# The low-rank matmuls of the FFN's first projections, issued once per tile in four row groups

## What was changed

For tiles from the sixth on, the rank-2 matmuls of half 0 are no longer issued at the end of half 0. All four (w1 and w3, halves 0 and 1) are issued at the end of half 1, with contraction rows at 0, 32, 64 and 96 of the array. The weights' rows and the small operand are stored a second time 64 rows further down; VectorE writes the operand's columns in two instructions in place of one.

```diff
--- before.py
+++ after.py
@@ -463,6 +463,13 @@
                 mm.then_inc(p_a2, 1)
 
             h.wait_ge(d_a2, 16)
+            def lowrank_q(t, hf_, row):
+                u1, u3 = at[("Q1", t, hf_)], at[("Q3", t, hf_)]
+                h.matmul(bank(u1)[:], qring[row:row + 2, t % QS, 16 * 128:17 * 128],
+                         xa[row:row + 2, hf_ * N:(hf_ + 1) * N], start=False, stop=True).then_inc(p_unit, 1)
+                h.matmul(bank(u3)[:], qring[row + 32:row + 34, t % QS, 17 * 128:18 * 128],
+                         xa[row + 32:row + 34, hf_ * N:(hf_ + 1) * N], start=False, stop=True).then_inc(p_unit, 1)
+
             pending = []
             for k, (t, hf_) in enumerate(q_order):
                 h.wait_ge(d_wq[t % QS], 16 * (t // QS + 1))
@@ -478,10 +485,12 @@
                 for kc in range(KDF):
                     h.matmul(bank(u3)[:], qring[:, t % QS, (KDF + kc) * 128:(KDF + kc + 1) * 128],
                              xf[:, kc, hf_ * N:(hf_ + 1) * N], start=(kc == 0), stop=False)
-                h.matmul(bank(u1)[:], qring[0:2, t % QS, 16 * 128:17 * 128],
-                         xa[0:2, hf_ * N:(hf_ + 1) * N], start=False, stop=True).then_inc(p_unit, 1)
-                h.matmul(bank(u3)[:], qring[32:34, t % QS, 17 * 128:18 * 128],
-                         xa[32:34, hf_ * N:(hf_ + 1) * N], start=False, stop=True).then_inc(p_unit, 1)
+
+                if t < QS:
+                    lowrank_q(t, hf_, 0)
+                elif hf_:
+                    lowrank_q(t, 0, 0)
+                    lowrank_q(t, 1, 64)
                 if k == 1:
                     transpose_x(6)
                 if k == 3:
@@ -841,9 +850,14 @@
                 settle()
                 if t == 4:
                     h.wait_ge(p_unit, at[("TA", 0)] + 1)
-                h.tensor_scalar(xab[:, t % 4, 0:2, 0:2],
-                                asum[:, 1, :].rearrange("p (c r) -> p c r", r=2), rstd[:, 0, c], -0.5,
-                                op0=ALU.mult, op1=ALU.mult).then_inc(v_xa, 1)
+                for i in range(2):
+                    o = h.tensor_scalar(xab[:, t % 4, 2 * i:2 * i + 2, 0:2],
+                                        asum[:, 1, :].rearrange("p (c r) -> p c r", r=2), rstd[:, 0, c], -0.5,
+                                        op0=ALU.mult, op1=ALU.mult)
+                    if i == 0:
+                        o.then_inc(v_step, 1)
+                        settle()
+                o.then_inc(v_xa, 1)
 
 
             for k in range(N_D):
@@ -1123,8 +1137,9 @@
     w13_h = np.zeros((IT, 128, W13B), dtype=f)
     w13_h[:, :, 0:8 * 128] = tiles(L0_ffn_w1q[flat], IT, KDF)
     w13_h[:, :, 8 * 128:16 * 128] = tiles(L0_ffn_w3q[flat], IT, KDF)
-    w13_h[:, 0:2, 16 * 128:17 * 128] = L0_ffn_b1[flat].reshape(IT, 128, 2).transpose(0, 2, 1)
-    w13_h[:, 32:34, 17 * 128:18 * 128] = L0_ffn_b3[flat].reshape(IT, 128, 2).transpose(0, 2, 1)
+    for row in (0, 64):
+        w13_h[:, row:row + 2, 16 * 128:17 * 128] = L0_ffn_b1[flat].reshape(IT, 128, 2).transpose(0, 2, 1)
+        w13_h[:, row + 32:row + 34, 17 * 128:18 * 128] = L0_ffn_b3[flat].reshape(IT, 128, 2).transpose(0, 2, 1)
 
     def blocks(w, k):
```

## The program it belongs to

```python
def _qlora_linear(x, wq, A, B):
    w = jnp.tile(wq, (1, 4))
    base = x @ w.T
    lora = x @ A.T @ B.T
    return base + lora * LORA_SCALING
gate = jax.nn.silu(_qlora_linear(x, w1q, a1, b1))
up = _qlora_linear(x, w3q, a3, b3)
return _qlora_linear(gate * up, w2q, a2, b2)

x = _layernorm(x + _L0_attn_ref(x, L0_attn_w_gate, L0_attn_w_up, L0_attn_w_down), axis=-1)
x = _layernorm(x + _L0_ffn_ref(x, ...), axis=-1)
```

## Where the time went without the edit

| | |
|---|---|
| time, median of 3 | 4756.72 us (4756.35 to 4757.09) |
| profiled execution: its time, its span | 4753.74 us, 4752.2 us |
| TensorE matmul busy | 4598.0 us, 97% of the span |
| VectorE, ScalarE busy | 37%, 24% |
| chain of waits: TensorE; L475, L479, L481 | 85%; 7%, 6%, 1% |
| L481 and L483, 172 matmuls each, busy | 66.4 and 66.3 us |

### Its profile

One profiled execution on the slowest core, in us unless ns is written; L12 is line 12 of the kernel. 1 busy time (PEld: TensorE's weight loads), 2 busy tenths in 40 slices (PEclk: granted clock), 3 DMA queues, 4 the chain that ended last, 5 costly groups with the idle time before them and its releaser, 6 DMA issues.

```text
span 4752.2 us, 55989 instructions; the slowest of 8 cores (4747.2 to 4752.2 us)
## 1 busy us (share of the span) xinstructions
PE 4598.0 (97%) x21328; PEld 2044.4 (43%) x21328; DVE 1756.6 (37%) x2714; ACT 1131.4 (24%) x1082; POOL 207.4 (4%) x392
## 2 busy tenths in 40 slices
PE   6999999999999999999998999999997999999997
PEld 2444444444444444444443444444443344444443
DVE  0111111111189979981123212104665432233113
ACT  0111111111198868860000000000111211111113
POOL 0000000000000000000000000000000000000000
PEclk9999999999999999999999999999998999999999
DMA  8766666666755575555559889767886544445547
GB/s 143 148 131 137 128 134 131 142 137 134 187 126 120 112 196 120 112 124 118 117 139 245 221 205 236 173 150 162 169 174 151 116 75 75 75 75 86 137 76 193
DMA packets 251895, 668.90 MB, mean 141 GB/s; under 512 B 27120, under 2 KB 68080, under 8 KB 218352
## 3 DMA queue, kind: packets, MB, share of 16 engines
q0 software_dynamic: 58800, 353.83, 43.5%
q1 hardware_dynamic: 164032, 238.61, 16.8%
q10 hardware_dynamic: 28800, 72.89, 4.2%
HBM read 867.52 MB, written 151.52 MB: 214 GB/s over the span
## 4 chain that ended last, share of the span: by engine, by line
PE 85%; DMA 7%; DVE 5%; issue 1%; ACT 0%; SPq 0%; DVEq 0%; another core or an unknown queue 0%; POOL 0%; ACTq 0%; POOLq 0%
PE bank L409 26%; PE bank L370 24%; PE bank L392 20%; PE bank L475 7%; PE bank L479 6%; DMA qin<-qscr 2%; DVE jd L678 2%; PE bank L481 1%; PE bank L357 1%; DMA tok<-ktok 1%; DVE djunk L883 1%; DMA sin<-sscr 1%; DMA xtb<-xT 1%; DMA ar<-a 1%; DMA wring<-w 1%
## 5 line engine op out<-in xcount | busy, mean ns | idle before, releaser
L392 PE MATMUL bank<-xtb,wring 128*128 128x512 bf16 x5504 | 1197.3, 381 | 23.6 <-DVE qo L752 23.6
L370 PE MATMUL bank<-xtb,wring 128*128 128x512 bf16 x5248 | 1135.5, 380 | 6.3 <-DMA wring<-wg 6.3
L392 PEld LDWEIGHTS bank<-xtb,wring 128*128 128x128 bf16 x5504 | 540.2, 98 | 680.9 <-issue 37.7
L370 PEld LDWEIGHTS bank<-xtb,wring 128*128 128x128 bf16 x5248 | 514.1, 98 | 627.7 <-issue 10.2
L556 ACT ACTIVATE ja<-tok,thr 128x6272 int8<-128x6272 f16 x120 | 663.0, 5525 | 192.5 <-DMA tok<-ktok 89.8
L678 DVE TENSOR_SCALAR_CACHE_REDUCE jd<-tok,thr 128x4736 uint8<-128x4736 f16 x120 | 616.8, 5140 | 47.9 <-DMA tok<-ktok 47.7
L409 PE MATMUL bank<-wring,pc 128*128 128x512 bf16 x2048 | 449.0, 382 | 6.4 <-DMA wring<-wd 6.4
L409 PE MATMUL bank<-wring,pb 128*128 128x512 bf16 x2048 | 442.2, 379 | 0.0
L661 DVE CAST sst<-gs 128x512 bf16<-128x512 f32 x172 | 74.7, 434 | 976.3 <-ACT gs L527 964.1
L573 ACT ACTIVATE ajunk<-ro 128x512 bf16<-128x512 f32 x64 | 40.4, 632 | 1530.9 <-DVE ro L872 1530.9
L479 PE MATMUL bank<-xf,qring 128*128 128x512 bf16 x1376 | 326.7, 380 | 5.8 <-ACT xf L590 5.8
(11 more groups left out here) (111 smaller groups left out, 1946.3 us busy)
## 6 DMA issues: line engine op xcount, KB each, us to landing
wring<-wg POOLq DMA_DIRECT2D x86, 1024.0 KB, 10.0
wring<-wu POOLq DMA_DIRECT2D x86, 1024.0 KB, 8.7
wring<-wd POOLq DMA_DIRECT2D x80, 1024.0 KB, 13.6
qring<-w POOLq DMA_DIRECT2D x86, 576.0 KB, 6.5
rscr<-ro ACTq DMA_DIRECT2D x192, 256.0 KB, 8.5
rin<-rscr SPq DMA_DIRECT2D x128, 256.0 KB, 11.7
sscr<-sst SPq DMA_DIRECT2D x86, 256.0 KB, 9.4
kscr<-kst SPq DMA_DIRECT2D x86, 256.0 KB, 9.7
```

The costliest lines, as they stand in the source:

```text
L370: mm = h.matmul(bank(u)[:], wring[:, w % 4, kc * 128:(kc + 1) * 128], xtb[:, kc, hf_ * N:(hf_ + 1) * N], start=(kc == 0), stop=(kc == KC - 1))
L392: mm = h.matmul(bank(u)[:], wring[:, w % 4, kc * 128:(kc + 1) * 128], xtb[:, kc, hf_ * N:(hf_ + 1) * N], start=(kc == 0), stop=(kc == KC - 1))
```

## Forecast, written ahead of the run

TensorE was taken to bound the FFN's first projections, without waiting; 4756.7 - 32 (pairs) + 2 (products standing alone) + 1.4 (queued drains) + 2 (second write) = 4730 us, with 4721 to 4742 us in 8 of 10 cases.

## Measured

Change in run time: -0.59%.

The changed kernel takes 4729.98 us (median of 5 runs), the kernel before 4756.72 us; the ratio is 0.9941 with a 95% interval of 0.9929 to 0.9953, so 0.59% faster (0.47 to 0.71%). Executions in which the cores of a die ran at a lower clock throughout are left out of the ratios, and of the medians given for the experiments. The profiled execution took 4729.25 us, and its slowest core spans 4727.7 us.

A forecast was written before the change was run, and what follows sets the result against it.

The forecast's parts named there:

- The main cause: FFN's first projections: in 81 tiles two pairs of two-row matmuls become one group of four, removing 32 us.
- The price of a pair: First projections: a pair of two-row matmuls costs 0.40 us, its slot and the changes to row groups and back.
- Its 32 us: First projections: the saving of 81 x 0.40 us, all on the path.
- four row groups fill one slot: End of a first-projection tile: four row groups take one 0.32 us slot, as four column groups do.
- the result for two pairs: First projections: two pairs one after the other would still leave about 4747 us.
- Some 20 of the second projection's rank-2 products: Between full matmuls: about 20 products now stand alone, each paying its own change, 0.1 us each, 2 us given back.
- Releasing half 0 half a tile later: First projections: half 0's drain ends 1.93 us after the group starts, far ahead of its bank's next use 3.5 us on.
- The second write of the small operand: Eight token tiles where TensorE partly idles: an added VectorE step costs 0.2 us each, 2 us given back.
- The two drains that queue at the stage's end: End of the first projections: only there do two drains queue, some 1.4 us given back.

## Looking back

### Why the prediction was right

The forecast was 4730 us, 4721 to 4742; the kernel took 4729.98 us. The main cause is as named: in the FFN's first projections half of the 162 interruptions of the full matmuls are gone, and the four two-row matmuls of a tile, in four row groups, take the slot that two took. A tile of these projections went from 7.76 to 7.34 us, and the whole stretch from 665.04 to 633.27 us (mean of the cores, which agree to 0.14 us), 31.8 us less, on an engine that waits for nothing there.

- The price of a pair was put at 0.40 us, a slot and two changes of shape. It is 0.42 by the two tile times, and without any rank-2 matmul in these tiles the group of four proved to cost 0.43 us. The forecast had counted the sixteen full matmuls of a half as twice the 1.74 us of the first eight, 3.48 us; with nothing between them they take 3.45 us (half of the 6.91 us of a tile without rank-2 matmuls). Its 32 us is 34 by the measured price (81 x 0.42).
- That four row groups fill one slot was inferred from two row groups that start together and from four column groups in one slot. It held. When the four were instead issued as two pairs in the same two row groups, at the same place, the stretch took 650.18 us, 16.9 us longer. So the 31.8 us have two halves: 14.9 us come from interrupting once a tile instead of twice, whatever the row groups, and 16.9 us from running four at once. The forecast had not told these apart, and had put the result for two pairs at 4747 us; it measured 4745.2 us.
- Some 20 of the second projection's rank-2 products were to stand alone between full matmuls, at 0.1 us each, 2 us. In the trace 21 do; one costs 0.43 us alone and 0.32 us behind other low-rank matmuls, so 2.3 us. 34.0 - 2.3 = 31.7 fits the 31.8 us; no run changed this alone.
- Releasing half 0 half a tile later was to cost nothing, since its banks are needed again long after they are drained. It held: both drains end 2.5 us after the group's start, the first of the banks is written again 3.8 us after it, and TensorE does not wait.
- The second write of the small operand was put at 0.2 us in each of eight token tiles, 2 us. It takes 0.34 us, and the seam between the stages, where the FFN's input is written and transposed tile by tile, became 2.9 us longer. With this write alone, put into the kernel before, the seam was 74.48 us as in the changed kernel, against 71.57. The 0.2 us came from a reading that does not carry it: 0.57 us a step is 25 us over 44 VectorE instructions, pauses included, while they are busy 0.33 us each (14.46 us over 44).
- The two drains that queue at the stage's end were put at 1.4 us; the stretch from the last rank-2 matmul to the first matmul of the last stage became 1.1 us longer (3.58 us, from 2.47).
- Missed: behind these two drains TensorE's clock fell on three of eight cores for the first matmuls of the last stage, so that 76 of them took 18.25 us instead of 16.56 us. With the last tile alone released half by half again, all eight cores kept the clock at 1.00, and the stretch in front was back at 2.50 us.

So single terms were off by up to 2 us, in both directions, and the hit to 0.02 us is luck; that the sum came out within a few us is not. Taken over the mean of the eight cores, the profiled spans fell by 25.4 us (the median times, of the slowest core, by 26.7): 31.8 less, 2.9 and 1.1 more, and 1.9 us more in the last stage, 0.4 us before the seam. The last two were not forecast. The clock accounts for 0.6 of the 1.9 us (1.7 us on three of eight cores); the rest lies within what the last stage differs between the cores of one execution (344.9 to 348.5 us before, 345.5 to 352.0 after), and its cause stays open.

The Trainium skill, on the page "TensorEngine Tiling (Array Packing)", Key Properties, says that changing the tiling mode, "not just tile", drains the engine. The traces agree: at each change the weight load begins only with its matmul, and a place of low-rank work costs 0.42 us, while a second pair behind it, in the same two row groups, adds only 0.209 us.

### What to carry to other kernels

A small matmul between full ones costs its slot and two changes of shape, here 0.21 and 0.21 us; so collect what has the same shape in one place first (14.9 us here), and then put it side by side in the free row groups (another 16.9 us). Before delaying a result for that, check that its bank is needed later than the drain ends, and treat the last round apart: here nothing followed that could hide two drains, and the clock fell behind them on some of the cores.

### What the runs showed of the hardware

- Four matmuls of two contraction rows by 512 columns, in row groups 0, 32, 64 and 96, each adding into another bank on all 128 partitions, start within 0.01 us and take the 0.32 us to the next full matmul that two take.
- Two pairs in the same row groups, one behind the other, start 0.22 us apart: the second pair's weights load 0.01 us after the first pair starts, so while it runs. The Trainium skill, on the page "TensorE: Matmul & The Clock Gate", Part 3, "The mechanism", says in its list of what overlaps that a load does so with matmuls in flight only when the row groups differ, but in the text before it that the background weight buffer will do as well. Here the row groups were the same, so the measurement goes against the list and agrees with the text.
- Behind two idle waits of TensorE close to each other, 1.16 to 1.38 us and 0.46 to 0.63 us, its clock fell to the lower level, 1.2 GHz, on 10 of 24 cores: on core 4 of the changed kernel the granted clock is 0.81 over the next 9 us, and weight loads there start 0.43 us apart (4377.19, 4377.61, 4378.04 us), twice the 0.216 us of a tile's full matmuls (6.91 us for 32). Behind one wait of 1.16 us it fell on none of 24. These are profiles of three executions on either side.
